# Two projections of each of two steps are placed behind a normalisation instead of ahead of it

**Trace summary.** How to read it: one execution, slowest core, us unless ns; L and a number is a source line. 1 busy time by engine, 2 the same in 40 slices (tenths; PEclk the granted TensorE clock), 3 DMA queues, 4 the chain that set the end, 5 groups by cost and what they waited for, 6 DMA issues and landing times.

```text
span 1172.6 us, 29516 instructions
## 1 busy us (share of the span) xinstructions
PE 881.4 (75%) x12187; PEld 432.8 (37%) x12187; DVE 847.7 (72%) x1425; ACT 666.2 (57%) x1015; POOL 353.0 (30%) x417
## 2 busy tenths in 40 slices
PE   0577776887887887886677678777788798788875
PEld 0355553343343344343222223332433344344322
DVE  6799947778888888787878856556576567566735
ACT  3233331665556555543466466547667777677786
POOL 3233242212312312203030264453333423523230
PEclk9999987899999999887789889988999989899999
DMA  8700052445235225133212141154265344544125
GB/s 136 236 19 18 25 120 62 104 87 128 63 70 128 60 73 129 52 87 83 50 50 56 45 107 44 46 148 106 64 167 132 94 128 121 139 116 105 53 85 159
DMA packets 115383, 108.30 MB, mean 92 GB/s; under 512 B 14113, under 2 KB 108210, under 8 KB 114866
## 3 DMA queue, kind: packets, MB, share of 16 engines
q1 hardware_dynamic: 108146, 94.85, 32.3%
q0 software_dynamic: 7104, 11.57, 3.7%
HBM read 64.65 MB, written 48.33 MB: 96 GB/s over the span
## 4 chain that ended last, share of the span: by engine, by line
PE 39%; DVE 19%; ACT 13%; issue 10%; another core or an unknown queue 2%; POOL 1%; DMA 1%; SPq 0%; ACTq 0%; DVEq 0%; POOLq 0%
PE a_psO L1206 12%; DVE a_maxes L1430 9%; ACT a_Pt L1277 8%; PE a_psS L1188 5%; PE a_psS L1168 5%; PE a_psS L1053 3%; PE a_psM L1147 2%; PE a_psM L1081 1%; ACT a_Pt L1273 1%; PE a_psM L1153 1%; PE a_psM L1224 1%; DVE xn L1465 1%; ACT parts L1248 1%; PE a_psM L1109 1%
## 5 line engine op out<-in xcount | busy, mean ns | idle before, releaser
L1430 DVE TENSOR_REDUCE a_maxes<-a_psS 128x2 f32<-128x1024 f32 (+3 forms) x432 | 507.0, 1183 | 191.0 <-PE a_psS L1053 168.9
L1277 ACT ACTIVATE a_Pt<-a_psS,alpha 128x512 f32<-128x512 f32 x512 | 315.3, 698 | 114.8 <-PE a_psS L1053 96.3
L1168 PE MATMUL a_psS<-K,Q 60*64 60x512 bf16 (+3 forms) x2048 | 183.4, 371 | 96.1 <-ACT a_Pt L1277 42.1
L1206 PE MATMUL a_psO<-a_Pt,V 128*32 128x512 f32 (+3 forms) x2048 | 241.6, 561 | 14.9 <-ACT a_Pt L1277 11.7
L1188 PE MATMUL a_psS<-Q,K 63*64 63x512 bf16 (+3 forms) x2048 | 182.1, 372 | 37.6 <-DVE a_maxes L1430 30.5
L1273 ACT ACTIVATE a_Pt<-a_psS 128x1024 f32<-128x1024 f32 (+1 forms) x176 | 162.5, 944 | 83.7 <-PE a_psS L1053 83.1
L313 POOL TENSOR_TENSOR qkf<-qkf,parts 128x512 f32<-128x512 f32 x32 | 37.0, 1157 | 326.4 <-ACT parts L1248 323.8
L1168 PEld LDWEIGHTS a_psS<-K,Q 60*64 60x64 bf16 x2048 | 61.6, 113 | 173.4 <-ACT a_Pt L1277 61.7
L1188 PEld LDWEIGHTS a_psS<-Q,K 63*64 63x64 bf16 x2048 | 59.2, 108 | 175.6 <-DVE a_maxes L1430 76.3
L1053 PE MATMUL a_psS<-dist,eye 64*64 64x64 bf16 x2048 | 106.8, 199 | 0.0
L1570 POOL DMA_INDIRECT y<-spare,r_sent_id x64 | 61.6, 962 | 120.0 <-ACT spare L1309 60.4
(11 more groups left out here) (231 smaller groups left out, 1278.5 us busy)
## 6 DMA issues: line engine op xcount, KB each, us to landing
stack<-parts SPq DMA_DIRECT2D x192, 128.0 KB
expert_w<-in_expert_w SPq DMA_DIRECT2D x96, 128.5 KB
Q<-stack SPq DMA_DIRECT2D x64, 192.0 KB
K<-stack SPq DMA_DIRECT2D x64, 192.0 KB
xs<-in_c_no_token SPq DMA_DIRECT2D x24, 258.0 KB, 5.9
slots_flat<-xs SPq DMA_DIRECT2D x24, 258.0 KB
xnT<-xnT_dram SPq DMA_DIRECT2D x16, 256.0 KB
slots_flat<-y SPq DMA_DIRECT2D x16, 256.0 KB, 4.5
```

The source lines that it names most:

```text
L1168: pe.matmul(banks[HEAD_ROWS * hf:HEAD_ROWS * (hf + 1), b, x * w:(x + 1) * w], Q[rows, k % 4, q, at:at + HEAD_ROWS], K[rows, k % 4, q, 0:w] ...
L1206: m = pe.matmul(psO[32 * j:32 * (j + 1), q0:T], V[:, (k - 2) // 2 % 2, kt, r, j, :], Pt[:, (nB.at(k) + unit) % RING, h % 2, x // 2 * w:(x ...
L1277: m = act.activation(Pt[:, u % RING, b, :], scores[:, b, :], ACT.Exp, bias=0.0, scale=n.alpha[:, h:h + 1])
L1430: dve.tensor_reduce(maxes[:, k % 2, i, :, heads[0] // 2:heads[0] // 2 + pairs], src, AX, ALU.max, negate=True).then_inc(a_free, 1)
```

**Starting point.**

| | before |
|---|---|
| median of 3 runs | 1180.3 us (1180.26 to 1183.22) |
| profiled execution, its own time | 1174.48 us |
| its span | 1172.6 us |
| PE busy | 881.4 us (75%) |
| DVE busy | 847.7 us (72%) |
| ACT busy | 666.2 us (57%) |
| POOL busy | 353.0 us (30%) |
| chain that ended last | PE 39%, DVE 19%, ACT 13%, issue 10% |

**Task.**

```python
xn = _layernorm(x)                                  # layer 0
x = x + attn0(xn) + fp4_ffn(xn)                     # causal attention; quantised FFN
xn = _layernorm(x)                                  # layer 1
qkv = xn @ qkv_w.T + qkv_b                          # L1 attention
logits = q @ k.T / sqrt(8) - softplus(alpha) * dist
attn = softmax(logits) @ v @ out_w.T + out_b
scores = softmax(xn @ Wg)                           # L1 mixture of 32 experts, top 2
y = sum(top_w[e] * (gelu(xn @ W1[e] + b1[e]) @ W2[e] + b2[e]))
x = x + attn + y
```

**Modification.** In steps 16 and 18 (the even ones from 16 that come before the first of `SCATTER_STEPS`) Q's projection stands in slot 10 instead of 7, and K's in slot 12 instead of 9. The new entries in a slot stand behind those of `routing_steps`, so step 18 goes "LN", Q, "XT", K, "LG" where it went Q, "RS", V, K, "LN", "XT", "LG". In step 16 "RN" stands ahead of "LN" and Q in slot 10. Every engine that works through the list takes the new order. No instruction is added or taken away.

```diff
         if k // 2 + 1 < 2 * SEQS:
             layer = (k // 2 + 1) // SEQS
-            at = {"C": 2, "Q": 6, "K": 8} if layer == 0 else {"Q": 10, "K": 12} if k in EXPERT_STEPS else {"Q": 7, "K": 9 if wide else 8}
+            at = {"C": 2, "Q": 6, "K": 8} if layer == 0 else {"Q": 10, "K": 12} if k in EXPERT_STEPS else {"Q": 10, "K": 12} if k < SCATTER_STEPS[0] and wide else {"Q": 7, "K": 9 if wide else 8}
             side += [(at[p], ("PN", p)) for p in projections(layer)]
```

**Predicted.** The prediction took chains through VectorE, with step 18's normalisation on the path, as the bound. At most about 7.3 us saved, less some 3 us for PSUM tile waits, net about 4.3 us, gave 1176 us, between 1171 and 1181.

**Outcome.** Run time went down by 0.73%.

The changed kernel takes 1170.4 us (median of 19 runs, 1164.7 to 1179.7) where the kernel before takes 1180.5 us (19 runs, 1174.0 to 1191.0). The ratio is 0.9927 with a 95% interval of 0.9907 to 0.9948, so the change saves 8.6 us of 1180 (6.1 to 11.0). 1176 us was forecast, with a range of 1171 to 1181; the ratio puts the time at 1171.7 us for the 1180.3 us that the forecast started from. That is inside the range, but near its edge: the gain is twice the 4.3 us that were forecast.

The account below looks back on a forecast made before the run.

Parts of the forecast that it names:

- The path: In step 18 the normalisation is on the path: TensorE stands idle for 3.53 us until VectorE's normalised tile is done.
- The rival: With only GpSimd's splits moved, the old product order in the PSUM tile keeps 1180 us within 2 us; no chance given.
- the two engines hinder each other in SBUF: VectorE beside GpSimd's splits: four tile instructions took 4.11 us in step 18, against 1.12 us with GpSimd idle.
- The sum of what could be saved: Steps 16 and 18, on chains through VectorE: at most about 7.3 us saved by putting root and tile copy before the splits.
- the wait of 1.32 for the root: Step 18: VectorE waits 1.32 us for GpSimd's inverse root, begun only after Q's split; all of it could be saved.
- 3.0 of xn: Step 18: VectorE's four instructions for the normalised tile fall from 4.11 to 1.12 us, saving at most 3.0 us.
- 1.9 of xn: Step 16: VectorE's four instructions for the normalised tile fall from 3.06 to 1.12 us, saving at most 1.9 us.
- 1.1 of the statistics: Step 16: VectorE's statistics no longer run beside a GpSimd split, saving at most about 1.1 us.
- the 3 us taken off for the shared PSUM tile: Slots 10 to 13, and Q behind step 16's routing product: about three more TensorE waits like one of 0.92 us, some 3 us lost.
- The writes to the stack: Stack writes come some 7 us later, but a whole step lies between them and their reader.
- The way to the other side: PSUM tile waits each hold back scores by 2 us or more; six outweigh the gain, giving about 1186 us.

**Why the time fell by 8.6 us, and what the prediction had right and wrong.**

**The forecast in short.** It took the normalisation to be on the path, put what GpSimd's splits cost there at 7.3 us, took off some 3 us for closer neighbours in the shared PSUM tile, and came to 4.3 us. The path and the sum of the costs were right. The 3 us were not lost over the two steps, and TensorE's clock was not in the sum; so the gain was 8.6 us.

**The main cause.** In steps 16 and 18 GpSimd split Q and K while VectorE was normalising and before GpSimd itself made the inverse root. The change puts both splits behind. With that alone, by reordering GpSimd's instructions and leaving the projections in their old slots, the kernel took 1170.8 us against 1180.8 (ratio 0.9920, 0.9892 to 0.9947), as much as the whole change (0.9927). The rival, that the new order of the products in the one PSUM tile is needed for the gain, is out: in that run the order was the old one. The lengths of single steps below come from one profile of each kernel, from VectorE's first instruction of a step to that of the next.

**That the two engines hinder each other in SBUF was right, and the rows show how.** This is the timeline of step 16 of the kernel before, VectorE and GpSimd only:

```profile
528.42 1.16 POOL L313 TENSOR_TENSOR qkf<-qkf,parts 128x512 f32<-128x512 f32 x1 [20.97 <-ACT parts L1248]
528.48 1.21 DVE L1430 TENSOR_REDUCE a_maxes<-a_psS 128x2 f32<-128x1024 f32 x1
...
529.66 1.33 POOL L315 TENSOR_TENSOR parts<-qkf,zeros 128x512 bf16<-128x512 f32 x1
...
529.75 1.26 DVE L1449 TENSOR_TENSOR ln_m<-ln_stats 128x4 f32<-128x4 f32 x1
...
531.07 1.16 POOL L317 TENSOR_TENSOR parts<-qkf,parts 128x512 bf16<-128x512 f32 x1
531.12 1.12 DVE L1452 TENSOR_TENSOR ln_dm<-ln_dm 128x4 f32<-128x4 f32 x1
```

VectorE's instruction of four columns starts at 529.75 and ends at 531.01, where GpSimd's split instruction ends (529.66 + 1.33 = 530.99). The second ends at 532.24, and GpSimd's at 532.23. VectorE doesn't slow down in proportion; it stands until GpSimd's instruction is over. The normalised tile (xn) of step 18 shows the same. Here three of its four instructions stand singly, as narrow windows of the timeline give them, beside the three of K's split:

```profile
607.45 1.28 DVE L1465 TENSOR_SCALAR xn<-x,ln_mean,ln_rstd 128x128 f32<-128x128 f32 x1 [1.32 <-POOL ln_rstd L1585]
607.49 1.16 POOL L313 TENSOR_TENSOR qkf<-qkf,parts 128x512 f32<-128x512 f32 x1
608.65 1.42 DVE L1465 TENSOR_SCALAR xn<-x,ln_mean,ln_rstd 128x128 f32<-128x128 f32 x1
608.73 1.26 POOL L315 TENSOR_TENSOR parts<-qkf,zeros 128x512 bf16<-128x512 f32 x1
609.99 1.31 DVE L1465 TENSOR_SCALAR xn<-x,ln_mean,ln_rstd 128x128 f32<-128x128 f32 x1
610.07 1.15 POOL L317 TENSOR_TENSOR parts<-qkf,parts 128x512 bf16<-128x512 f32 x1
```

Each ends 0.08 us after the GpSimd instruction beside it, and the fourth, with none beside it, takes 0.34 us. The reduction at 528.48 reads PSUM, and with 1.21 us beside a split it is as fast as without (1.22 us at 530.82 in the changed kernel, beside no split). GpSimd loses nothing here: its three instructions take 1.16, 1.26 and 1.15 us beside xn, and 1.16, 1.26 and 1.16 us where they were moved behind it.

The Trainium skill has a rule for this in "SBUF — State Buffer", section "SBUF: two separate sides": the port pair that VectorE and GpSimd share is an exclusive lock, which the one that starts first holds for its whole instruction while the other fully blocks; on VectorE's side this goes for instructions with two SBUF inputs and for a two-port mode. The trace agrees in that the block lasts until the end of the other's instruction. It doesn't show whether xn's instructions run in such a mode, nor who had the lock first: by the profile's times xn's first instruction starts 0.04 us before GpSimd's and waits all the same.

**The sum of what could be saved was right, in part by luck.** It was put at 7.3 us: 4.3 in step 18 (the wait of 1.32 for the root and 3.0 of xn) and 3.0 in step 16 (1.9 of xn and 1.1 of the statistics). With the splits alone moved, the transposes, which wait for xn, started 3.64 us earlier in step 18 (608.07 against 611.71, all else equal up to there). In step 16 they started 4.24 us earlier behind the start of the step (24.91 against 29.15 us), but 0.5 us of that is the clock at the start of the step. The kernel with 22 extra products in step 18 has the step 16 of before and had its clock at full speed there too; against it the gain is 3.7 us. These are its rows, for Q's product and the transposes, with the step's start at 515.21:

```profile
525.88 1.12 PE L1081 MATMUL a_psM<-xnT,aw_q 128*128 128x512 f32 x2 [0.16 <-DVE x L1542]
...
543.84 1.09 PE L1108 MATMUL a_psM<-ident,xn 128*128 128x128 f32 x4 [1.57 <-DVE xn L1468]
```

And these are the same with the splits alone moved, with the start at 520.70:

```profile
531.38 1.13 PE L1081 MATMUL a_psM<-xnT,aw_q 128*128 128x512 f32 x2 [0.15 <-DVE x L1539]
...
545.61 1.12 PE L1105 MATMUL a_psM<-ident,xn 128*128 128x128 f32 x4
```

Q stands at 10.67 and 10.68 us of the step, the transposes at 28.63 and 24.91. Together that is 7.4 us, but as two misses that cancel: step 18 gave 0.7 us less than forecast and step 16 0.7 us more, since both blocked instructions of its statistics count (K's product, which waits behind them, came 2.07 us earlier) and the forecast had one.

**The step that failed was the 3 us taken off for the shared PSUM tile.** Three more waits of 0.92 us were expected, since Q, the transposes, K and the router's product now follow each other closely. Setting the changed kernel against the one with only the splits moved shows what the order does. In step 18 it saves 3.1 us (33.51 to 30.40), with the clock at full speed in both, and all of it ahead of the transposes. V now stands away from Q's copies, and its wait of 0.92 us is gone; so is the pile of exponentials behind K's copies, for which TensorE waited 1.64 us (the longest such wait after is 1.0 us). In step 16 the order costs: 36.65 against 33.64 us. There Q stands right behind the routing product, as this row of the changed kernel's timeline shows:

```profile
536.43 2.07 PE L1081 MATMUL a_psM<-xnT,aw_q 128*128 128x512 f32 x2 [2.27 <-DVE r_run L1479]
```

So that wait was real, 2.27 us and not 0.92, but the other step gave as much back. The two kernels take the same time (ratios 0.9927 and 0.9920). The 3.0 us of step 16 are not all order: about 0.5 us are the clock at the start of that step, as above, which makes the order's cost some 2.5 us.

**The clock was left out of the sum.** Before, TensorE did next to nothing from 608 to 612 us, and its granted clock fell from full speed (2.4 GHz) to half (1.2 GHz). These are windows of 2 us of the kernel before, with the granted clock behind the busy times:

```profile
608.00:610.00 2.00, 0.17 (x4) 0.00 (x0) 2.00 (x3) 0.00 (x0) 1.91 (x2) 0.90 0.48 133
610.00:612.00 2.00, 0.29 (x2) 0.33 (x3) 2.00 (x4) 0.00 (x0) 1.51 (x2) 0.50 0.00 0
612.00:614.00 2.00, 2.00 (x24) 1.04 (x26) 0.74 (x2) 1.13 (x2) 1.15 (x2) 0.50 0.58 155
...
616.00:618.00 2.00, 2.00 (x20) 1.07 (x16) 0.76 (x1) 0.00 (x0) 0.00 (x0) 0.89 0.43 159
```

From the transposes to the end of the router's product it took 6.3 us there (611.71 to 617.97) and 4.9 us with the splits moved and the clock at 1.00 (608.07 to 613.02). These 1.3 us are put down to the clock. Keeping TensorE busy in the gap with 13 extra products, with xn as slow as ever and the transposes where they were, gave 1.4 us in that step, which agrees, and lost 1.1 us in the next. Step 19 took 38.9 to 39.1 us in that kernel, in the changed one and in those with the splits alone or step 18 alone moved, whose clock held in step 18. In all four it shows a stretch at half clock that the kernel before lacks. In windows of 3 us, first the kernel before, 5.2 to 11.2 us behind the start of step 19, then the changed kernel at the same place:

```profile
629.00:632.00 3.00, 1.43 (x24) 0.40 (x17) 2.67 (x6) 2.62 (x5) 0.00 (x0) 1.00 0.00 0
632.00:635.00 3.00, 2.05 (x44) 0.95 (x43) 2.86 (x7) 2.47 (x5) 0.00 (x0) 1.00 0.01 4
...
618.00:621.00 3.00, 1.43 (x24) 0.39 (x17) 2.66 (x6) 2.62 (x5) 0.00 (x0) 0.83 0.57 144
621.00:624.00 3.00, 2.79 (x36) 1.08 (x28) 1.63 (x5) 1.47 (x3) 0.00 (x0) 0.60 0.67 118
```

So the longer step 19 goes with that stretch. That holding the clock in step 18 causes it is not shown: with 22 extra products the clock held and step 19 took 37.8 us, and with only step 16 moved it fell in step 18 and again in step 19, which took 39.1 us. The clock is a second cause, and a small one over the two steps. In step 16 the kernel with the splits alone gained a further 2.0 us behind its transposes (6.24 less 4.24), where the clock was at half before and at full speed now; no run isolates these. How long the clock stays down differs: with only step 16 moved it was down for 13.7 us around the same gap, against 6.8 before, and step 18 was 2.3 us longer.

"TensorE: Matmul & The Clock Gate" of the Trainium skill, section "What's actually happening", has TensorE's clock set to half or full by how busy it has been. The windows of the gap agree (0.17 and 0.29 us busy of 2 us, then half); the uneven length of the stretch at half they leave unexplained.

**Both splits were in the way, K's more.** With K alone moved, xn took 1.12 us, but VectorE waited 2.35 us for the root behind Q's split and TensorE's gap was still 2.33 us. The transposes of step 18 came 3.03 us earlier, which is the 3.0 us of xn in full. With both splits behind they came 3.6 us earlier. Taking away the root's lateness added 0.6 us, not the 1.32 us of the sum, since xn was then done at 607.12 and TensorE was busy with the products with V until 608.1. The kernel with K alone moved gained 3.1 us (ratio 0.9974, 0.9943 to 1.0005), not told from nothing.

**The writes to the stack** (the split parts that SyncE's queue brings to DRAM) were rightly put at no cost. In the changed kernel the first of them came 11.4 us later in step 16 and 5.7 in step 18 (7 were forecast), and SyncE's queue loaded the result of step 16 at 554.67 us, 40.0 us behind the start of the step against 38.7 before. TensorE needs it only in step 18, from 582 us on. With only step 16 moved, step 17 took 31.02 us against 30.97. **The way to the other side** (waits in the PSUM tile that hold back scores, 1186 us) didn't come: the longest such wait was the 2.27 us.

**The account** for the profile of the kernel with only the splits moved: 7.4 us at the transposes, 0.5 us from the clock at the start of step 16, 3.3 us put down to the clock behind the transposes (2.0 and 1.3, of which the 2.0 are not isolated), less 1.3 us in step 19, makes 9.9 us. Its four steps are 9.8 us shorter, and the timed median 9.4 us. For the whole change the order adds 3.1 and takes 3.0. What stays open is how the two steps share the timed gain: step 18 alone gave 8.0 us (4.4 to 11.6) and step 16 alone 5.6 us (2.1 to 9.0), too wide to tell.

**What to carry to other kernels.**

Ask of each large GpSimd instruction on SBUF which VectorE instruction can meet it: a tiny one on the path can cost as much as the whole GpSimd instruction, and the sign is a group whose longest instruction is several times its shortest (335 and 1419 ns here) with the same shape. Put short work that others wait for ahead of long work that nobody waits for on the same engine, and try it on that engine alone first: the other engines' order need not move. Before a gain is cut for neighbours in a shared buffer, count also the waits that the old neighbours had.

**What the runs showed of the hardware that was not expected.**

Two kernels with the same step 18 gave it the same length, 30.40 us, in two executions, and the same goes for step 16's 39.88 us, while whole executions of one kernel lie up to 17 us apart (1174.0 to 1191.0). What spreads them wasn't tried; the one large difference looked at, step 23 with 31.2 and 35.0 us, goes with a mean granted clock of 0.89 and 0.85. In four of the five kernels that avoided the stretch at half clock in step 18, one turned up early in step 19, which took 1.1 to 1.3 us more. And a float32 product of 128 by 128 by 128 ran as two passes at 0.118 us each (44 in 5.18 us), the price of keeping TensorE busy.
